# Graph attention on one core: GpSimd's fills removed, and two of its waits changed

**Trace summary.** The page is one execution under the profiler, slowest core; times in us unless marked ns, Lnnn a source line. Parts: engine busy times, 40 slices in busy tenths (PEclk is TensorE's granted clock), DMA queues, the critical chain, the costliest instruction groups (busy, mean ns, idle before and its releaser), DMA issues. The chain is left out here.

```text
span 4871.6 us, 86651 instructions
## 1 busy us (share of the span) xinstructions
PE 3627.7 (74%) x17590; PEld 2862.5 (59%) x17591; DVE 3643.8 (75%) x9884; ACT 2135.4 (44%) x5069; POOL 3754.9 (77%) x4715
## 2 busy tenths in 40 slices
PE   2696777777777779999866777777777677777879
PEld 1344555555555578888434555555555466766756
DVE  5696989888888866666657988888888744444468
ACT  0113665665566534444114655665565333333322
POOL 3116888888888568888778888888888388888857
PEclk9898999999999989999988999999999798989889
DMA  3366666666666477777667667666666366666668
GB/s 86 121 203 206 195 196 200 196 194 198 195 195 197 118 164 161 156 156 161 135 140 206 195 197 202 194 196 195 197 194 201 105 133 129 122 126 129 130 172 234
DMA packets 667819, 831.78 MB, mean 171 GB/s; under 512 B 138118, under 2 KB 508226, under 8 KB 667494
## 3 DMA queue, kind: packets, MB, share of 16 engines
q0 software_dynamic: 261248, 480.06, 42.1%
q1 hardware_dynamic: 373387, 320.32, 21.8%
q10 hardware_dynamic: 32860, 28.05, 2.0%
HBM read 753.54 MB, written 124.16 MB: 180 GB/s over the span
## 5 line engine op out<-in xcount | busy, mean ns | idle before, releaser
L872 POOL DMA_INDIRECT kv<-kv_scratch,src_u x1760 | 1787.7, 1016 | 331.8 <-POOL spacer L852 160.3
L1143 PE MATMUL sum_p<-msg,hot_s 128*128 128x273 f32 x3520 | 964.9, 417 | 687.9 <-issue 401.2
L1344 POOL DMA_INDIRECT sum_scratch<-ysum,dest x700 | 1103.5, 1576 | 226.3 <-issue 150.6
L1143 PEld LDWEIGHTS sum_p<-msg,hot_s 128*128 128x128 f32 x3520 | 645.5, 195 | 946.5 <-issue 580.0
L1131 PE MATMUL qe<-sums,hot_q 128*128 x3520 | 864.8, 390 | 71.2 <-ACT hot_q L903 52.4
L1131 PEld LDWEIGHTS qe<-sums,hot_q 128*128 128x128 f32 x3520 | 678.9, 196 | 193.7 <-issue 77.8
L912 ACT ACTIVATE hot_s<-iota_f,ndrel_u 128x128 f32<-128x128 f32 x1760 | 559.5, 391 | 239.6 <-PE sum_p L1143 239.0
L1009 DVE SCALAR_TENSOR_TENSOR sums<-sums,keep,sum_p 128x273 f32 x880 | 434.7, 494 | 262.1 <-PE sum_p L1143 259.3
L983 DVE TENSOR_TENSOR prod<-qe,kv 128x1024 f32<-128x1024 f32 x440 | 536.1, 1218 | 60.7 <-DMA kv<-kv_scratch,src_u 49.5
L998 DVE TENSOR_TENSOR msg<-kv,turned 128x1024 f32<-128x1024 f32 x440 | 533.6, 1213 | 5.9 <-PE sum_p L1143 5.4
L990 DVE TENSOR_REDUCE S<-prod 128x32 f32<-128x1024 f32 x440 | 534.8, 1215 | 0.6
(11 more groups left out here) (249 smaller groups left out, 5262.8 us busy)
## 6 DMA issues: line engine op xcount, KB each, us to landing
drow<-drel_scratch SPq DMA_DIRECT2D x220, 256.0 KB
ea<-in_edge_attr SPq DMA_DIRECT2D x104, 512.0 KB
srow<-in_src_rows SPq DMA_DIRECT2D x104, 512.0 KB
kv<-kv_scratch,src_u POOLq DMA_INDIRECT x1760, 3.7
kv_scratch<-res SPq DMA_DIRECT2D x100, 256.0 KB, 2.1
hin<-h_scratch SPq DMA_DIRECT2D x154, 128.0 KB
h_scratch<-res SPq DMA_DIRECT2D x150, 128.0 KB, 1.7
masks<-mask_scratch SPq DMA_DIRECT2D x110, 128.2 KB
```

The lines of the kernel that those rows point to most:

```text
L872: g.indirect_dma_start(out=kv[:, slot, :], out_offset=None, in_=KVd, in_offset=bass.IndirectOffsetOnAxis(ap=src_u[:, par, u:u + 1], axis=0 ...
L1143: ins = pe.matmul(sum_p[i][:, 0:XW], hot_s[:, q % 2, 2 * i + u, :], msg[:, q % 2, 2 * i + u, :], start=(u == 0), stop=(u == 1))
L1344: g.indirect_dma_start(out=sum_d[r], out_offset=bass.IndirectOffsetOnAxis(ap=dest[:, k, j:j + 1], axis=0), in_=ysum[:, k, j, :], in_offset ...
```

**Timings so far.**

| | before |
|---|---|
| median of three runs | 4875.31 us |
| profiled execution | 4873.34 us |
| its span | 4871.6 us |
| TensorE busy | 3627.7 us (74%) |
| VectorE busy | 3643.8 us (75%) |
| ScalarE busy | 2135.4 us (44%) |
| GpSimd busy | 3754.9 us (77%) |
| mean granted clock of TensorE | 0.945 |

**Reference program.**

```python
for l in range(2):
    xn = layernorm(h, ln1_g[l], ln1_b[l])
    q = (xn @ wq[l] + bq[l]).reshape(n, 8, 32)
    k = (xn @ wk[l] + bk[l]).reshape(n, 8, 32)
    v = (xn @ wv[l] + bv[l]).reshape(n, 8, 32)
    scores = einsum('ehd,ehd->eh', q[dst], k[src]) * scale
    m = segment_max(scores, dst)
    ex = exp(scores - m[dst])
    z = segment_sum(ex, dst)
    attn = ex / z[dst]
    agg = segment_sum(attn[:, :, None] * v[src], dst)
    h = h + agg.reshape(n, 256) @ wo[l] + bo[l]
    ...
```

**Modification.** Three things change in the attention stage, all on GpSimd. The fills behind three of the four gathers of a quad are gone, with their tile and their semaphore. Ahead of the first gather of quad c (counted through the layer from 0) it also waits until TensorE has finished the query product of quad c - 3. Ahead of the copy of weights for quad c it waits for the sums of quad c - 1, where it waited for those of quad c - 2.

```diff
-                spacer = sb(ph, "spacer", [P, P], bf16)
...
-                            wait(g, sum_s, c - 1)
+                            wait(g, sum_s, c)
                             g.sem_inc(pool_go, 1)
                             g.tensor_copy(msg[:, q % 2, :, D:D + 2 * H],
                                           W[:, par, :, 4 * q:4 * q + 4].rearrange("p r u -> p u r")).then_inc(wcopy_s, 1)
 
-                        def space(n, u):
-
-                            wait(g, spaced, n * 3 * GQ + u // 4 * 3 + max(u % 4 - 1, 0))
-                            g.sem_inc(pool_go, 1)
-                            g.memset(spacer[:, :], 0.0).then_inc(spaced, 1)
...
                                 if j % 2 == 0:
                                     wait(g, msg_s, n * GQ - RING * GQ + j // 2 + 1)
+                                    wait(g, q_s, n * GQ - GQ + j // 2 + 2)
...
-                                    if u % 4 != 1:
-                                        space(n, u)
-                                    elif not isinstance(m, int) or m >= 0:
+                                    if u % 4 == 1 and (not isinstance(m, int) or m >= 0):
                                         weights(m, w_par, quad)
```

More of the change, by code:

```diff
@@ L750, in attend @@
                 s = Names(pool)
-                consts, dve_ready, pool_go, block_s, spaced = s.many(5)
+                consts, dve_ready, pool_go, block_s = s.many(4)
                 src_in, ndrel_in, drow_in = s.many(2), s.many(2), s.many(2)
```

**Predicted.** GpSimd was taken to pace attention, with the gain bounded by VectorE's 259 us of waiting. Less about 120 us for the new waits, about 140 us off 4875 us gave 4735 us, range 4640 to 4850 us (8 in 10).

**After the run.** Run time went down by 2.8%.

The median after the change is 4737.55 us (4733.2 to 4739.91) against 4875.17 us (4871.27 to 4883.1) for the kernel before in the same session: 137.6 us less, a ratio of 0.9716 with a 95% interval of 0.9706 to 0.9727.

The account below looks back on a forecast made before the run.

Parts of the forecast that it names:

- GpSimd sets the pace before the change: In attention GpSimd never rests, one quad taking 5.66 us; it sets the pace except in the step with the chain of maxima.
- A quad of GpSimd would fall from 5.66 to between 4.5 and 5.0 us: On GpSimd in attention, three fills with their gaps are 1.17 us a quad, 516 us over 440 quads.
- the prediction's second figure: GpSimd's quad in attention after the change: up to 5.0 us if gathers keep a gap of 0.17 us between them.
- The gain is bounded by VectorE's 259 us of waiting: In attention VectorE waits 259 us for TensorE's sums; the gain can't be larger, since behind that stands VectorE's own work.
- The new waits take back 110 to 140 us: The new waits on GpSimd in attention cost 1.0 to 1.3 us per period of four quads, over 110 periods.
- The loss in three short steps of four: In three steps of four GpSimd needs more than VectorE's 4.21 us and may no longer run ahead in the long fourth.
- The way to the other side: Two signals lock GpSimd, TensorE and VectorE without slack: period 24 us instead of 23, 4985 us; chance of slower 0.12.

**Why the time came out as forecast, and the sum behind it did not.**

A quad is the work on four units of 128 edges: four gathers of GpSimd, one copy of weights, and before the change three fills. There are 440 quads in the two layers.

**The main cause** is the removal of the fills alone. With the fills taken out and the old waits kept the kernel took 4725.32 us against 4873.71 us, 148.4 us less. With the new waits put in and the fills kept it took 4879.96 us, 6 us more. GpSimd set the pace of the attention stage. With the whole change its quad went from 5.66 us to 5.40 us at the median, and the two stretches from a layer's first gather to its last became 135.0 us shorter, of 137.6 us measured.

**GpSimd sets the pace before the change: right.** In the kernel before only 24 of its 1760 gathers had more than 0.35 us of idle time ahead of them. Cutting its work alone moved the time at once, twice: with fills of 2 columns in place of 128 the kernel took 110 us less, with no fills 148 us less.

**A quad of GpSimd would fall from 5.66 to between 4.5 and 5.0 us: wrong, and this is the step that failed.** The prediction took the fill and its gap, 0.39 us, as wholly saved, or all but a gap of 0.17 us. The traces show an idle of 0.30 us between two gathers without a fill between them, so that a fill gone gives 0.09 us and not 0.39 us. The quad fell by 0.26 us at the median, not by 0.66 to 1.17 us. With fills of 0.11 us the distance from the start of one gather to the next was 1.31 us, the same as with no fill: no gather here started sooner than 0.30 us after the end of a gather just ahead, and a short fill hides in that time. The trace of before shows this gap in 22 places: in the first quads of each layer there is no copy of weights yet, so that the second and the third gather of a quad stand side by side (timeline of GpSimd, before):

```profile
394.88 1.01 POOL L872 DMA_INDIRECT kv<-kv_scratch,src_u  x1 [0.17 <-POOL spacer L852]
396.20 1.00 POOL L872 DMA_INDIRECT kv<-kv_scratch,src_u  x1 [0.30 <-issue]
```

With 0.30 us for 0.17 us in the prediction's second figure, the quad would have been 5.4 us, and the shorter quad worth under 120 us.

**The gain is bounded by VectorE's 259 us of waiting: right as a bound, wrong as a size.** The prediction let GpSimd drop out as the pacer, so that nearly all of this wait would go and only the locks between the engines would hold part of it back. It fell to 142 us, and GpSimd still seems to pace most quads: of the 164 distances between copies in 900 us, 149 are within 0.04 us of its own 5.40 us. What supports this beside the distances is one kernel whose last gather of each quad fetched 32 rows: GpSimd's time for it fell by 0.08 us, the quad by 0.06 us.

**The new waits take back 110 to 140 us: wrong by a factor of ten.** They cost 6 us with the fills in place and about 11 us without them (4737.55 us measured with both parts of the change, 137.6 us of gain, against 148.4 us for the fills alone). The 11 us rest on times whose ratios have touching intervals; the length of the two layers from first gather to last differs by 12.3 us. The loss in three short steps of four, which the prediction feared, is not there: the median of a quad is 5.40 us with the new waits and without. What they cost comes in single events. Once a layer TensorE stands idle, for 4.52 us in the first, and its next query product takes 3.77 us and not 1.89 us, at a granted clock of 0.71. With the new waits a gather then waits 4.00 us for that product; with the old ones the gathers keep their usual 0.31 us through the same event. Leaving out the first 30 us of each layer, the gathers that waited more than 0.35 us have 14.0 us above the ordinary 0.30 us after the change, and 2.4 us with the fills gone and the old waits.

**A long idle that was not seen.** The kernel before loses 1.41 us more than its usual gap every 21 quads, 20 times, some 28 us in all. It hangs on the fills waiting each for the fill just ahead: with full fills that wait three fills back, and write three tiles in turn, the kernel took 4846.29 us against 4875.01 us, 28.7 us less, and the rhythm was gone. With the fills it left the changed kernel too. Why it comes at all stays open. A guess was that GpSimd's sequencer loads its instructions there and, held at a wait, cannot do so ahead of time; no run shows such a load. In three of these places (up to 793.53, 914.20 and 1035.30 us in the kernel before) the DMA queues that carry instructions moved nothing in the last 2 us.

The sum by what was measured: 0.26 us x 440 = 114 us from the shorter quad; 31.4 us from gathers that waited long before, nearly all of it the long idle (33.8 us above their ordinary gap before, 2.4 us with the fills gone); less 11.6 us for the waits (14.0 - 2.4 us). That makes 134 us of 137.6 us. The forecast took 120 us of cost from 259 us of saving and came to about 140 us, 4735 us. That 4737.55 us came out is luck: the saving was taken too large by about 110 us (259 for 148) and the cost by as much (120 for 11). The number was right and the way to it was not. The way to the other side, that the two waits lock the engines into a loop of 24 us for four quads, was not seen: four quads take 21.8 us in the mean.

**What to carry to other kernels.**

When an instruction is to be taken from between two others, ask what idle time it covers: the gain is its length and its own gap, less the gap that its neighbours will have without it. Look through the whole trace for a place where the neighbours already stand side by side; here the first quads of each layer had it, and the steady stretch did not. A wait for the newest instruction of the engine's own queue may cost more than its own length: waiting three fills back gave 28.7 us here, for two more small tiles. A wait on a signal that mostly comes early cost nothing in the ordinary quad here, and was paid for in the few places where the other engine fell back.

**What the runs showed of the hardware.**

- An indirect DMA that follows another on GpSimd starts 0.30 to 0.31 us after the end of the one ahead; behind a copy or a fill it is 0.17 to 0.19 us. Sequencer instructions between two gathers, two in place of each fill, left the distance from start to start at 1.31 us.
- A gather of 32 rows took 0.92 us of GpSimd, one of 128 rows 1.00 us: of the two sizes tried, a quarter of the rows saved 8% of the time. The rows land 3.9 us after issue (median, the page of after), long after the record has ended. By the Trainium skill, Perfetto Trace Analysis, section DMA Instruction — SWDGE (GPSIMD), such a record ends when the descriptors have been written, and not when the data has moved. The trace agrees with the second half: the record of 1.00 us is over long before the 3.9 us. No run here shows the writing of descriptors.
- A fill of 128 columns (bf16, 128 partitions) took 0.22 us and one of 2 columns 0.11 to 0.12 us.
- The granted clock of TensorE stayed near its upper level (0.98 before, 1.00 after, over 600 to 1600 us), with TensorE busy for 73% and 76% of that stretch. After 4.52 us without work, 1190 to 1200 us show 0.71, and a group of eight products took 3.77 us in place of 1.89 us.
